# Graph attention on eight cores: low-part value matmuls and row sums as four column tiles

**Profile.** How to read it: one execution, slowest core, us unless ns; L and a number is a source line. 1 busy time by engine, 2 the same in 40 slices (tenths; PEclk the granted TensorE clock), 3 DMA queues, 4 the chain that set the end, 5 groups by cost and what they waited for, 6 DMA issues and landing times. The chain is left out here.

```text
span 2046.9 us, 34473 instructions; the slowest of 8 cores (2036.3 to 2046.9 us)
## 1 busy us (share of the span) xinstructions
PE 1769.1 (86%) x12604; PEld 1139.9 (56%) x12604; DVE 1549.2 (76%) x2892; ACT 1057.6 (52%) x1791; POOL 908.8 (44%) x734
## 2 busy tenths in 40 slices
PE   2788888898996769999999999999999679999982
PEld 2678888896443425545455555555555436666661
DVE  5798888874447698787879797979732688888864
ACT  0244444453443516666666666666677344445441
POOL 0488888883004003333333333333343426666660
PEclk9899999997997969999999999999999779999995
DMA  7455555500002412222222222222100220000000
GB/s 227 160 171 165 165 165 166 165 22 16 1 1 60 130 42 94 73 83 74 92 73 87 69 94 64 94 71 94 53 1 1 58 69 1 1 1 2 1 1 9
DMA packets 49467, 149.19 MB, mean 73 GB/s; under 512 B 10034, under 2 KB 13874, under 8 KB 49172
## 3 DMA queue, kind: packets, MB, share of 16 engines
q1 hardware_dynamic: 48724, 145.42, 23.3%
q0 software_dynamic: 576, 1.57, 0.3%
HBM read 141.60 MB, written 0.26 MB: 69 GB/s over the span
## 5 line engine op out<-in xcount | busy, mean ns | idle before, releaser
L1039 POOL TENSOR_TENSOR ga_probs_lo<-ga_probs,ga_probs_hi 128x512 f16<-128x512 f32 x256 | 306.5, 1197 | 609.2 <-ACT ga_probs_hi L1147 609.2
L1146 ACT ACTIVATE ga_probs<-ga_pt 128x512 f32<-128x512 f32 x512 | 305.8, 597 | 293.1 <-PE ga_pt L1211 293.1
L369 POOL TENSOR_TENSOR gat_logits<-gat_logits,gat_nm 128x512 f32<-128x512 f32 x240 | 323.2, 1379 | 113.2 <-DVE gat_logits L407 113.2
L1057 DVE CUSTOM_DVE_ANT_0 ga_junk<-ga_pm,ga_nm 128x1024 bf16<-128x1024 f32 x256 | 309.5, 1218 | 83.3 <-PE ga_pm L1166 82.8
L1147 ACT ACTIVATE ga_probs_hi<-ga_pt 128x512 f16<-128x512 f32 x512 | 302.7, 591 | 0.0
L510 PE MATMUL gat_po<-gat_V,gat_probs 128*128 128x129 f32 x2048 | 280.2, 293 | 0.4 <-ACT gat_probs L467 0.4
L1117 DVE TENSOR_TENSOR ga_probs_lo<-ga_probs,ga_probs_hi 128x512 f16<-128x512 f32 x256 | 226.6, 890 | 70.4 <-ACT ga_probs_hi L1147 70.1
L1492 POOL TENSOR_TENSOR sa_probs_lo<-sa_probs 128x1024 f16<-128x1024 f32 (+2 forms) x192 | 216.8, 1142 | 140.4 <-ACT sa_probs L1618 140.0
L467 ACT ACTIVATE gat_probs<-gat_logits,gat_f2s 128x512 f32<-128x512 f32 x256 | 182.6, 721 | 158.3 <-PE gat_po L510 79.7
L510 PEld LDWEIGHTS gat_po<-gat_V,gat_probs 128*128 128x128 f32 x2048 | 259.0, 205 | 3.0 <-ACT gat_probs L467 2.2
L1618 ACT ACTIVATE sa_probs<-sa_pt 128x1024 f32<-128x1024 f32 (+15 forms) x256 | 159.6, 624 | 177.9 <-PE sa_pt L1563 176.4
(11 more groups left out here) (311 smaller groups left out, 2835.0 us busy)
## 6 DMA issues: line engine op xcount, KB each, us to landing
gat_adj<-in_adjT SPq DMA_DIRECT2D x128, 512.0 KB, 5.3
ga_adj<-in_adj SPq DMA_DIRECT2D x128, 512.0 KB, 3.5
in2T<-in_inlayer2T SPq DMA_DIRECT2D x1, 2048.0 KB, 9.5
sa_KS<-sa_khi SPq DMA_DIRECT2D x16, 128.0 KB, 2.6
sa_QS<-sa_qhi POOLq DMA_DIRECT2D x8, 128.0 KB, 3.8
sa_KS<-sa_klo SPq DMA_DIRECT2D x8, 128.0 KB, 2.7
sa_causA<-in_causal_rows SPq DMA_DIRECT2D x1, 512.0 KB
sa_QS<-sa_qlo POOLq DMA_DIRECT2D x4, 128.0 KB, 4.4
```

The lines of the kernel that those rows point to most:

```text
L369: pool.tensor_tensor(L[:, u % LS], L[:, u % LS], NM[:, c % 2, j], ALU.add).then_inc(masked_pool, 1)
L1039: pool.tensor_tensor(Pl[:, n % PSL], Pr[:, n % PSL], Ph[:, n % PSL], ALU.subtract).then_inc(lows_pool, 1)
L1057: dve.tensor_tensor_reduce(junk[:, i % 2], pm[:, i % 2], NM[c % 2][:, q // 4, keys], 1.0, -2 * BIG, ALU.add, ALU.max, mx[:, h, q // 4, q % ...
L1146: nc.scalar.activation(Pr[:, n % PSL], pt[:, n % 2], ACT.Exp).then_inc(probs, 1)
```

**Timings so far.**

| | us |
|---|---|
| time, median of 3 (lowest to highest) | 2047.92 (2044.02 to 2062.02) |
| the profiled execution's own time | 2048.7 |
| its span on the slowest core | 2046.9 |
| first value matmul of graph attention, start | 758.4 |
| last value matmul of graph attention, start | 1581.4 |
| TensorE busy in the whole span | 1769.1 (86%) |
| VectorE | 1549.2 (76%) |
| ScalarE | 1057.6 (52%) |
| GpSimd | 908.8 (44%) |

**Reference program.**

```python
# _L1_gnn_ref: N = 4096, HEADS = 2, DH = DV = 64
q = (x @ Wq).reshape(N, HEADS, DH)
k = (x @ Wk).reshape(N, HEADS, DH)
v = (x @ Wv).reshape(N, HEADS, DV)
scores = jnp.einsum('nhd,mhd->hnm', q * SCALE, k)
scores = jnp.where(adj[None, :, :] > 0, scores, NEG_INF)
attn = jax.nn.softmax(scores, axis=-1)
sat = jnp.einsum('hnm,mhd->nhd', attn, v).reshape(N, V_DIM)
out = jnp.concatenate([sat[:SIZE_U] @ weightr, sat[SIZE_U:] @ weightd], axis=0)
return jax.nn.leaky_relu(out + bias, negative_slope=0.01)
```

**Patch.** The low-part matmul and the counter matmul of a unit leave `values`. A new step `tails` does their work for a run of 3 or 4 units at a time: for each unit two matmuls with 32 value columns, one with the column of ones on the low part, and one with the column of ones on the high part, which write poB at partitions 0, 32, 64 and 96 (the row sum is now at 64 and 96, and We has a one in both rows). The runs stand right behind the maxima of the next chunk (in the last chunk at every fourth unit) and at the end of each head. `values` now waits for the high part only. High and low parts have 7 slots instead of 4; ScalarE's float32 exponential waits for the subtraction of the unit 4 before, its float16 one for the tails of the unit 7 before. Two units of three subtract on GpSimd, instead of one of two. To make room, the adjacency has one staging slot in this loop instead of two (four in the stage before it), and `junk` has one instead of two.

```diff
-    AS = 2
+    AS = 4
     PSL = 4
+    HSL = 7
     LAG = 3
+    TAIL = 3.3
-    BR = DH + 1
-    POOL_EVERY = 2
+    BR = 96 + 1
+    POOL_EVERY = 3
...
-            if n >= AS:
+            if n >= QN:
+                sp.wait_ge(converted, n)
+            elif n >= AS:
                 sp.wait_ge(converted, n + 1 - AS)
...
+                    ends = [t0 + (h + 1) * NT - 1 + LAG + 0.45 for h in range(H)]
+                    if c == NC - 1:
+                        turns = [t0 + 4.0 * i + 0.1 for i in range(2, U // 4)]
+                    else:
+                        turns = [t0 + 0.51 + H * q * step for q in range(QN + 2)]
+                    first = 0
+                    for turn in sorted(turns + ends):
+                        behind = [u for u in range(first, U) if t0 + u + TAIL <= turn or (turn in ends and u < (ends.index(turn) + 1) * NT)]
+                        if turn not in ends:
+                            behind = [u for u in behind if u < NT or turn > ends[0]]
+                        if behind:
+                            at += [(turn, "tails", c, (first, behind[-1] + 1))]
+                            first = behind[-1] + 1
...
-            on_pool = [u for u in range(U) if u % POOL_EVERY == POOL_EVERY - 1]
+            on_pool = [u for u in range(U) if u % POOL_EVERY]
...
                     for n in range(QN, NC * QN):
-                        read_adj(sp, n)
+                        read_adj(sp, n, 0, A[:])
...
+                        dve.wait_ge(reduced, i)
+                        dve.tensor_tensor_reduce(junk[:], pm[:, i % 2], NM[c % 2][:, q // 4, keys], 1.0, -2 * BIG,
...
                             if n >= PSL:
-                                act.wait_ge(used, n + 1 - PSL)
+                                act.wait_ge(*low_done(*divmod(n - PSL, U)))
                             nc.scalar.activation(Pr[:, n % PSL], pt[:, n % 2], ACT.Exp).then_inc(probs, 1)
-                            nc.scalar.activation(Ph[:, n % PSL], pt[:, n % 2], ACT.Exp).then_inc(highs, 1)
+                            if n >= HSL:
+                                act.wait_ge(used, n + 1 - HSL)
+                            nc.scalar.activation(Ph[:, n % HSL], pt[:, n % 2], ACT.Exp).then_inc(highs, 1)
...
                     def values(c, u):
 
                         n, h, j = c * U + u, u // NT, u % NT
-                        pe.wait_ge(*low_done(c, u))
+                        pe.wait_ge(highs, n + 1)
                         if j == 0 and c + h > 0:
                             pe.wait_ge(moved_a, c * H + h)
-                            pe.wait_ge(moved_b, c * H + h)
-                        nc.tensor.matmul(poA[:], V[:, j, h, 0:2 * DH], Ph[:, n % PSL], start=(j == 0), stop=(j == NT - 1),
+                        nc.tensor.matmul(poA[:], V[:, j, h, 0:2 * DH], Ph[:, n % HSL], start=(j == 0), stop=(j == NT - 1),
                                          skip_group_check=True)
-                        nc.tensor.matmul(poB[0:DH + 1], V[:, j, h, DH:2 * DH + 1], Pl[:, n % PSL], start=(j == 0), stop=False,
-                                         skip_group_check=True)
-                        nc.tensor.matmul(poB[0:DH + 1], counter[:], Ph[:, n % PSL], start=False, stop=False,
-                                         skip_group_check=True).then_inc(used, 1)
+
+                    def tails(c, first, end):
+
+                        for u in range(first, end):
+                            n, h, j = c * U + u, u // NT, u % NT
+                            pe.wait_ge(*low_done(c, u))
+                            if j == 0:
+                                pe.wait_ge(moved_b, 1 + c * H + h)
+                            low, high, one = Pl[:, n % HSL], Ph[:, n % HSL], V[:, j, h, 2 * DH:2 * DH + 1]
+                            for part in range(2):
+                                rows = slice(part * 32, (part + 1) * 32)
+                                nc.tensor.matmul(poB[rows], V[:, j, h, DH + part * 32:DH + (part + 1) * 32], low, start=(j == 0), stop=False,
+                                                 skip_group_check=True)
+                            nc.tensor.matmul(poB[DH:DH + 1], one, low, start=(j == 0), stop=False, skip_group_check=True)
+                            nc.tensor.matmul(poB[BR - 1:BR], one, high, start=(j == 0), stop=(j == NT - 1),
+                                             skip_group_check=True).then_inc(used, 1)
```

More of the change, by code:

```diff
@@ L829, in stage_graph_attention @@
         V = k.sb(outer, "ga_V", [P, NT, H, 2 * DH + 1], F16)
-        counter = k.sb(outer, "ga_counter", [P, DH + 1], F16)
         sumV = k.sb(outer, "ga_sumV", [1, H, DH + 1], F32)
@@ L834, in stage_graph_attention @@
         bias = k.sb(outer, "ga_bias", [P, D], F32)
-        A = k.sb(outer, "ga_adj", [P, AS, QW], I32)
+        A = k.sb(outer, "ga_adj", [P, QW], I32)
         NM0 = k.sb(outer, "ga_nm0", [P, CT, N], BF16)
@@ L838, in stage_graph_attention, with read_adj, to_mask @@
         converted = k.sem("ga_converted")
-        def read_adj(sp, n):
+        def read_adj(sp, n, slot, tile):
             c, q = divmod(n, QN)
             t, w = q // 4, q % 4
-            if n >= AS:
+            if n >= QN:
+                sp.wait_ge(converted, n)
+            elif n >= AS:
                 sp.wait_ge(converted, n + 1 - AS)
-            sp.dma_start(A[:, n % AS], a["adj"][(c * CT + t) * P:(c * CT + t + 1) * P, w * QW:(w + 1) * QW]).then_inc(adj_in[n % AS], 16)
-        def to_mask(dve, n, masks):
+            sp.dma_start(tile, a["adj"][(c * CT + t) * P:(c * CT + t + 1) * P, w * QW:(w + 1) * QW]).then_inc(adj_in[slot], 16)
+        def to_mask(dve, n, slot, tile, masks):
             q = n % QN
             t, w = q // 4, q % 4
-            dve.wait_ge(adj_in[n % AS], 16 * (n // AS + 1))
-            dve.tensor_scalar(masks[:, t, w * QW:(w + 1) * QW], A[:, n % AS], 0.0, -BIG, ALU.is_le, ALU.mult).then_inc(converted, 1)
+            uses = n // AS + 1 if n < QN else QN // AS + n - QN + 1
+            dve.wait_ge(adj_in[slot], 16 * uses)
+            dve.tensor_scalar(masks[:, t, w * QW:(w + 1) * QW], tile, 0.0, -BIG, ALU.is_le, ALU.mult).then_inc(converted, 1)
         with ExitStack() as ctx:
@@ L859, in stage_graph_attention @@
             Wv = k.sb(ctx, "ga_Wv", [P, D], F32)
+            A2 = k.sb(ctx, "ga_adj2", [P, AS - 1, QW], I32)
+            staged = [A[:]] + [A2[:, i] for i in range(AS - 1)]
             one16 = k.sb(ctx, "ga_one16", [P, 1], F16)
@@ L888, in _ @@
                     for n in range(QN):
-                        read_adj(sp, n)
+                        read_adj(sp, n, n % AS, staged[n % AS])
                     sp.wait_ge(late, 16 * 7)
@@ L896, in _ @@
                             (kB[DH:DH + 2], 1.0), (We2[:, :, :, D:D + 1], 0.0), (We[0:DH, :, :, D:D + 1], 0.0),
-                            (We[DH:BR], 0.0), (We[DH:DH + 1, :, :, D:D + 1], 1.0), (counter[:], 0.0), (counter[:, DH:DH + 1], 1.0))):
+                            (We[DH:BR], 0.0), (We[DH:DH + 1, :, :, D:D + 1], 1.0), (We[BR - 1:BR, :, :, D:D + 1], 1.0))):
                         pool.memset(tile, value).then_inc(filled, 1)
@@ L947, in _ @@
                         if n % 2:
-                            to_mask(dve, n // 2, NM0)
+                            to_mask(dve, n // 2, n // 2 % AS, staged[n // 2 % AS], NM0)
                     for c in range(NC):
@@ L962, in stage_graph_attention @@
             Pr = k.sb(ctx, "ga_probs", [P, PSL, CW], F32)
-            Ph = k.sb(ctx, "ga_probs_hi", [P, PSL, CW], F16)
-            Pl = k.sb(ctx, "ga_probs_lo", [P, PSL, CW], F16)
+            Ph = k.sb(ctx, "ga_probs_hi", [P, HSL, CW], F16)
+            Pl = k.sb(ctx, "ga_probs_lo", [P, HSL, CW], F16)
             mx = k.sb(ctx, "ga_mx", [P, H, CT, 4], F32)
-            junk = k.sb(ctx, "ga_junk", [P, 2, QW], BF16)
+            junk = k.sb(ctx, "ga_junk", [P, QW], BF16)
             mc = k.sb(ctx, "ga_mc", [P, H, CT], F32)
@@ L1038, in _ @@
                             pool.wait_ge(probs, n + 1)
-                            pool.tensor_tensor(Pl[:, n % PSL], Pr[:, n % PSL], Ph[:, n % PSL], ALU.subtract).then_inc(lows_pool, 1)
+                            pool.tensor_tensor(Pl[:, n % HSL], Pr[:, n % PSL], Ph[:, n % HSL], ALU.subtract).then_inc(lows_pool, 1)
                 @block.vector
@@ L1048, in convert @@
                             dve.wait_ge(trans, (c - 1) * U)
-                        to_mask(dve, c * QN + q, NM[c % 2])
+                        to_mask(dve, c * QN + q, 0, A[:], NM[c % 2])
                     def maximum(c, h, q):
@@ L1056, in maximum @@
                         dve.wait_ge(converted, c * QN + q + 1)
-                        dve.tensor_tensor_reduce(junk[:, i % 2], pm[:, i % 2], NM[c % 2][:, q // 4, keys], 1.0, -2 * BIG,
+                        dve.wait_ge(reduced, i)
+                        dve.tensor_tensor_reduce(junk[:], pm[:, i % 2], NM[c % 2][:, q // 4, keys], 1.0, -2 * BIG,
```

(7 more changed lines are left out.)

**Effect.** Change in run time: -3.5%.

The kernel takes 1980.60 us with the change (median of 5, lowest 1976.13) against 2047.92 before. The ratio is 0.9653, with a 95% interval of 0.9615 to 0.9691, so 67 us are gone by the medians and 3.5% by the ratio. The ratio leaves out executions in which the cores of one die were granted a lower clock than the others, such as one of 2013.96 us with the change. The profiled execution has a span of 1979.5 us.

The account below looks back on a forecast made before the run. The prediction took TensorE to set the pace, busy 97.65 of 100 us between the first and last value matmul. Its terms, 97 - 16 + 16 - 25 = 72 us saved, gave 1976 us, between 1940 and 2032.

Parts of the forecast that it names:

- Tiles at once: Units' tails on TensorE: four column tiles at 0.25 us replace two matmuls at 0.44, 97 us saved over 512 units.
- way to the other side: Tails on TensorE: weight loads do not hide, four matmuls serial, 0.88 us a unit, near 2270 us; slower by over 1%: 0.09.
- Switching: Tiling changes on TensorE around some 157 runs of tails, 0.10 us each, give back 16 us.
- Head ends: First value matmul of a head waits for ScalarE's copy alone, not VectorE's copy of the sums; 16 us saved.
- New waits: TensorE nears ScalarE's and VectorE's pace, one staging slot serialises transfer and conversion, GpSimd does more; 25 us taken back.

**Why the prediction was right.**

The main cause is the four column tiles at once. With them alone undone, and all else of the change kept, the kernel took 2063.76 us instead of 1980.60: they are worth 83 us, more than the whole gain of 67. The prediction put tiles less switching at 97 - 16 = 81 us, its time at 1976 us, and its range of 1940 to 2032 held the result. The terms, one by one:

- **Tiles at once, 97 us.** The prediction allowed 0.25 us for a unit's four tiles; the trace shows 0.22, one matmul, so 512 x 0.22 = 113 us of tail matmuls went. The prediction's way to the other side, four small matmuls one after another near 2270 us, did not happen: a unit's four weight loads and four matmuls fit into those 0.22 us.
- **Switching, 16 us for some 157 runs.** The trace has 149 runs, and each change of tiling costs 0.09 to 0.10 us. A run behind the maxima adds one change and one on its own two, near 18 us in all, so the size was right. The runs matter: with the tails of each unit on their own the kernel took 2031.65 us, and 51 of the 67 us were lost, though some 13 of these are idle time at the heads, where those tails waited for VectorE's copy of the sums again.
- **The two together, 81 us.** That this came so near the measured 83 is partly luck, as 113 less 18 would be 95. Of the missing 12 us, 8 stand under the maxima, which took TensorE 68.6 us with the tiles and 60.5 with full-array matmuls; part of that is waiting for VectorE, 12.0 us of idle time against 9.5. The rest is not accounted for.
- **Head ends, 16 us.** The value matmuls no longer wait for VectorE's copy of the sums; this mechanism was right. With that wait and the one for the unit's low part both put back, the kernel took 2005.42 us, so relaxing both is worth 25 us. The prediction priced the copy alone, and left out the low parts, for which TensorE then sat idle 11.2 us against 12.5 for the copy; what the copy is worth by itself was not measured. Part of it is the clock: after an idle time of 1.03 us (before the change) or 2.02 us (with the waits put back) in front of a head's first value matmul, TensorE ran at a granted clock of 0.50, 1.2 instead of 2.4 GHz, for some 3 us.
- **New waits, 25 us taken back.** This is the step that was off, in size and in place. The prediction spread 25 us over ScalarE, VectorE, the single staging slot and GpSimd. The trace of the changed kernel shows 42 us at one place, the scores behind a value matmul, waiting for ScalarE to empty one of two score banks. With the float16 exponential cut to a quarter of its width, and its result left incomplete, the kernel took 1942.65 us, 38 less, and 39 of those 42 us were gone. VectorE did wait 32.7 us for the staging slot, but the tails waited only 1.7 us for VectorE's subtractions and the maxima 12.0 us for VectorE, 4 more than before the change.

The measured terms add up: 83 for the tiles less switching, plus 25 for the waits that went, less the 42 read from the trace for the waits that came, is 66 us, and 67 were measured. What this tests is the 25 less 42, since the 83 and the 16 us that the rest of the change loses without the tiles make 67 by themselves. The prediction left out part of the gain, the low parts' wait, and made the price of the new waits too small; that these misses cancelled each other is luck.

Why do the scores wait when TensorE has more to do per unit than ScalarE? Between two runs TensorE has only scores and high values to do, about 4 x 0.22 = 0.88 us a unit, and ScalarE needs 0.599 + 0.598 = 1.20. So TensorE runs ahead until both banks are full and then waits. Behind a run of tails it is ScalarE that waits, at 873 us for 1.41 us; in the whole stage it waits 249.2 us for scores, so on average it is not the limit. The waits belong to the runs and not to the tiles: with full-array matmuls in the same runs they were as long, and that kernel was 16 us slower than the one before. Tiles without runs gained 16 us (with the wait for the copy back in part), runs without tiles lost 16, and both together gained 67.

What stays open: the larger share of GpSimd, the 7 slots and the staging slot were not undone one at a time; the trace shows only small waits around them. Nor was a third score bank tried, to see whether the 42 us go.

**What to carry to other kernels.**

When TensorE sets the pace and some of its matmuls fill only a few output columns, pack them as column tiles: four with different moving data cost as much as one. Collect them into runs, next to other work that changes the tiling anyway, since a change in and out cost some 0.2 us here, about as much as the four tiles of one unit save. Then look at the engine that feeds the other end: here collecting the tails bunched TensorE's scores, and the two banks between TensorE and ScalarE, which had cost no wait at an even pace, cost 42 us.

**What the runs showed of the hardware.**

- Weight loads of 32 columns are not shorter than those of 128 in the changed kernel's trace, a median of 97 ns for both (L1257 and L1244), and 80 ns for a single column, and yet the four loads and four matmuls of a unit fit into 0.22 us. The Trainium skill's page "TensorEngine Tiling (Array Packing)" (Restrictions) says that column tiling disables fast weight load; the equal 97 ns would fit that, but no run here tells it from another cause. The loads cost nothing here, as the 0.22 us show.
- Going from two 64-row tiles straight to four 32-column tiles took 0.31 us from start to start, about the same as going from either to the full array (0.31 and 0.32). So a run behind the maxima has one change of its own, and one on its own has two.
- The clock did not fall after every idle time of one length. In the changed kernel two idle times of 1.70 us in front of maxima, one from 876.6 and one from 1167.6 us, were followed by an average granted clock of 0.54 (878.0 to 881.5 us) and of 1.00 (1169.3 to 1172.3 us).
